# A linear-attention block with v repeated over head rows by DMA and head sums in column tiles

### Which function is being tuned?

```
def step(s, rkvw):                       # s: b, head, k, d
    r_t, k_t, v_t, w_t = rkvw
    a = k_t[:, :, :, None] * v_t[:, :, None, :]
    out = einsum('bhk,bhkd->bhd', r_t, u * a + s)
    return (a + w_t[:, :, :, None] * s, out)
att = scan over the 64 tokens
att = (att - mean(att)) * rsqrt(var(att) + 1e-5)   # over the 8 columns d of a head
x = x + (att * gn_w + gn_b) * silu(x_g @ Wg.T) @ Wo.T
```

### Which lines change?

A partition of v, of the output of the recurrence and of what follows up to Wo is now ordered (d, head) rather than (head, d): Wv, Wg, Wo, gn_w and gn_b are permuted once at the start. The rows of one column d of v are then 16 neighbouring partitions, and SyncE issues 16 DMAs a group, SBUF to SBUF, each of which writes 16 rows of v to 128 partitions of a scan buffer. There are four scan buffers in place of two. VectorE multiplies by k in place. The sum over rows gives 32 output rows for each of the four columns of a round, and each goes to its own 32 partitions of PSUM, with a weight of 32 columns in place of 128. The diff shows in this order: SyncE's transfers and where they are issued, ScalarE's state column, TensorE's repeat and sums, and VectorE's product with k.

```diff
+            def spread_v(j, first=False):
+                sp.wait_ge(*taken(j, "v"))
...
+                    for d in range(RD):
+                        at = place_of(d0 + d)
+                        rows_of_d = vT[at:at + P // S0, c].rearrange("h b t -> h (b t)")
+                        sp.dma_start(scan[r][:, d].rearrange("p b t -> p (b t)"),
+                                     rows_of_d[:, None, :].to_broadcast([P // S0, S0, NB * SEG]))\
+                            .then_inc(v_spread[r], 16)
...
                 next_mask1(i)
+                spread_v(i + 1)
                 next_x(i + 1)
...
-                if r >= 2:
-                    act.wait_ge(sig["p_used"], nth(j, "p_used", r - 1))
-                act.activation(scan[r % 2][:, :, :, 0], s0[:, c, :, d0:d0 + RD].rearrange("p b d -> p d b"), ACT.Copy)\
+                act.wait_ge(v_spread[r], (j + 1) * 16 * RD)
+                act.activation(scan[r][:, :, :, 0], s0[:, c, :, d0:d0 + RD].rearrange("p b d -> p d b"), ACT.Copy)\
...
-            def y_rep(j, r):
-                c, d0 = ROUNDS[r]
-                pe.wait_ge(*taken(j, "v"))
-                for k in range(SCANS):
-                    pe.wait_ge(*spare(j, "vrep", r, k))
-                    for e in range(DD):
-                        ins = pe.matmul(bank("vrep", r, k)[:, e * T:(e + 1) * T], rep[:, d0 + k * DD + e], vT[:, c],
-                                        start=True, stop=True)
-                    ins.then_inc(fills("vrep", r, k), 1)
             def y_col(j, r):
...
+                pe.wait_ge(sig["p"], nth(j, "p", (r + 1) * SCANS))
                 for d in range(RD):
-                    if d % DD == 0:
-                        pe.wait_ge(sig["p"], nth(j, "p", r * SCANS + d // DD + 1))
-                    ins = pe.matmul(bank("att")[:, chunk_cols(c)], pick[:, d0 + d], scan[r % 2][:, d, :, 0:L],
-                                    start=d0 + d == 0, stop=d0 + d == S0 - 1)
+                    rows_of_d = slice(d * P // RD, (d + 1) * P // RD)
+                    ins = pe.matmul(bank("att")[rows_of_d, chunk_cols(c)], pick[:, d0 // RD], scan[r][:, d, :, 0:L],
+                                    start=d0 == 0, stop=d0 == S0 - RD)
...
-                    dve.wait_ge(*full(j, "vrep", r, k))
-                    dve.tensor_tensor(scan[r % 2][:, k * DD:(k + 1) * DD, :, 1:],
-                                      bank("vrep", r, k)[:].rearrange("p (d b t) -> p d b t", d=DD, b=NB),
-                                      by_seq(kT[:, c])[:, None].to_broadcast([P, DD, NB, L]), ALU.mult)\
-                       .then_inc(drains("vrep", r, k), 1)
+                    kv = scan[r][:, k * DD:(k + 1) * DD, :, 1:]
+                    dve.tensor_tensor(kv, kv, by_seq(kT[:, c])[:, None].to_broadcast([P, DD, NB, L]), ALU.mult)\
+                       .then_inc(sig["expanded"], 1)
```

More of the change, by code:

```diff
@@ L66 @@
 NORMS = {"x": 4, "y": 2}
-CONSTS_BUILT = 63
+CONSTS_BUILT = 45
 FIXED = {"y_bonus": VRING[0], "x_half1": SRING[0], "x_half2": SRING[0], "x_half3": SRING[0]}
@@ L154, in psum_plan @@
         elif kind == "y_rep":
-            for k in range(RD // DD):
-                take("vrep", int(part), k, bank=VRING[k % len(VRING)])
+            pass
         elif kind == "y_col":
@@ L175 @@
     "gate_tanh": 1, "state_row": len(ROUNDS), "scanned": len(ROUNDS) * SCANS, "p": len(ROUNDS) * SCANS,
-    "p_used": len(ROUNDS) - 1, "ruk": C, "square": 1, "rstd_att": 1, "affine_att": 1, "gated": 1, "ffn_mix": 2 * C,
+    "p_used": len(ROUNDS) - 1, "expanded": len(ROUNDS) * SCANS, "ruk": C, "square": 1, "rstd_att": 1, "affine_att": 1, "gated": 1, "ffn_mix": 2 * C,
     "x2": 1, "kk_squared": 1, "resid": 5, "mask_rows": 1,
@@ L197, in build @@
         ident = sb("ident", [P, P])
-        head8 = sb("head8", [P, P])
         mean8 = sb("mean8", [P, P])
-        rep = sb("rep", [P, S0, P])
-        pick = sb("pick", [P, S0, P])
-        rowsel = sb("rowsel", [P, S0])
+        headsum = sb("headsum", [P, P])
+        pick = sb("pick", [P, S0 // RD, 2 * P // S0])
+        same_head = sb("same_head", [P, P // S0])
         kv8 = sb("kv8", [64, KVH])
@@ L227, in build @@
         colnames = ["L0_xattn_ln1_w", "L0_xattn_ln1_b", "L0_xattn_ln2_w", "L0_xattn_ln2_b", "L0_xattn_maa_x",
-                    "L0_xattn_time_decay", "L0_xattn_faaaa", "L0_xattn_gn_w", "L0_xattn_gn_b", "L0_xattn_ffn_maa_k",
+                    "L0_xattn_time_decay", "L0_xattn_faaaa", "L0_xattn_ffn_maa_k",
                     "L0_xattn_ffn_maa_r", "L2_xattn_ln1_w", "L2_xattn_ln1_b", "L2_xattn_q_b", "L2_xattn_k_b",
@@ L236, in build @@
             VROWS += size
-        VCOLS = VROWS + 2 * C
+        VCOLS = VROWS + 4 * C
         staged = sb("staged", [VROWS, P])
         staged_kv = sb("staged_kv", [C, 2 * P])
+        staged_gn, placed_gn = (sb(n, [2 * C, P]) for n in ("staged_gn", "placed_gn"))
         vec = sb("vec", [P, VCOLS])
@@ L248, in build @@
         bq1, bk1 = vec_of("bq1")[0:64], vec_of("bk1")[0:64]
-        kv3_b = vec[:, VROWS:VCOLS].rearrange("p (k c) -> p c k", k=2)
+        kv3_b = vec[:, VROWS:VROWS + 2 * C].rearrange("p (k c) -> p c k", k=2)
+        for k, n in enumerate(("L0_xattn_gn_w", "L0_xattn_gn_b")):
+            cols[n] = vec[:, VROWS + (2 + k) * C:VROWS + (3 + k) * C]
         bq1s = sb("bq1s", [64, GROUPS])
@@ L283, in build @@
         x5 = {"w": x5_w, "k": x5_k, "v": x5_v, "r": mix, "g": x5_w}
-        kT, vT, rT, gT = (sb(n, [P, C, T]) for n in ("kT", "vT", "rT", "gT"))
+        kT, rT, gT = (sb(n, [P, C, T]) for n in ("kT", "rT", "gT"))
+        vT = sb("vT", [P, C, NB, SEG])
         decay = sb("decay", [P, C, DD, NB, SEG])
-        scan = [sb(f"scan{k}", [P, RD, NB, SEG]) for k in range(2)]
+        scan = [sb(f"scan{k}", [P, RD, NB, SEG]) for k in range(len(ROUNDS))]
         t1, t1g = (scan[0][:, k].rearrange("p b t -> p (b t)")[:, 0:T] for k in range(2))
@@ L292, in build @@
         bonv = sx
-        rr_tok = vT[:, :, :].rearrange("p c t -> p (c t)").rearrange("p (n e) -> p n e", e=E)
+        rr_tok = vT[:, :, :, :].rearrange("p c b t -> p (c b t)")[:, 0:NP * E].rearrange("p (n e) -> p n e", e=E)
         kkT = kT
@@ L316, in build @@
         sizes = {"keyT": C * NB * LK3, "oT": C * T, "kblk": 2 * 2 * CH * LK3}
-        arena = sb("arena", [P, max(sum(sizes.values()), MI * T, 8 * C * E)])
+        arena = sb("arena", [P, max(sum(sizes.values()), MI * T, 9 * C * E)])
         keyT = arena[:, 0:sizes["keyT"]].rearrange("p (c b n) -> p c b n", c=C, b=NB)
@@ L324, in build @@
         hT = arena[:, 0:MI * T].rearrange("p (m t) -> p m t", m=MI)
+        natural_wo = arena[:, 8 * C * E:9 * C * E].rearrange("p (c e) -> p c e", c=C)
         natural = {w: arena[:, j * C * E:(j + 1) * C * E].rearrange("p (c e) -> p c e", c=C)
@@ L337, in build @@
         stored = sem("stored")
+        v_spread = [sem(f"v_spread{r}") for r in range(len(ROUNDS))]
         filled = [sem(f"filled{b}") for b in range(8)]
@@ L424, in keys, with place_of @@
             return keyT[:, c].rearrange("p b n -> p (b n)")[:, 0:NB * n]
+        def place_of(d):
+            return d % RD * (2 * P // S0) + d // RD * (P // S0)
         first_loads, late_loads = [], []
@@ L443, in build @@
         for w in turned:
-            load(natural[w], A(0, w).rearrange(chunks, p=P))
+            if w in ("Wv", "Wg"):
+                by_place = A(0, w).rearrange("(c h d) n -> d h c n", c=C, d=S0)
+                for d in range(S0):
+                    at = place_of(d)
+                    load(natural[w][at:at + P // S0], by_place[d])
+            else:
+                load(natural_wo if w == "Wo" else natural[w], A(0, w).rearrange(chunks, p=P))
         load(maa_w1[:], A(0, "maa_w1").rearrange(chunks, p=P))
@@ L452, in build @@
             load_vec(n, v)
+        for k, n in enumerate(("gn_w", "gn_b")):
+            load(staged_gn[k * C:(k + 1) * C], A(0, n).rearrange("(c p) -> c p", p=P))
         load_vec("stack", A(0, "maa_stack").rearrange("f e -> (f e)"))
@@ L541, in next_mask1 @@
                     load_mask1(j + 1, b)
+            def spread_v(j, first=False):
+                sp.wait_ge(*taken(j, "v"))
+                for r, (c, d0) in enumerate(ROUNDS):
+                    if not first and r < len(ROUNDS) - 1:
+                        sp.wait_ge(sig["p_used"], nth(j - 1, "p_used", r + 1))
+                    elif not first:
+                        sp.wait_ge(*full(j - 1, "att"))
+                    for d in range(RD):
[4 more added lines that the diff above has]
+                            .then_inc(v_spread[r], 16)
             def store(j):
@@ L559, in _ @@
             next_rows(0)
+            spread_v(0, first=True)
             next_x(0)
@@ L568, in _ @@
             next_mask1(NT - 2)
+            spread_v(NT - 1)
             store(NT - 2)
@@ L593, in _ @@
                                     pattern=[[-1, P]], channel_multiplier=1))
-            band(head8[:].rearrange("p (h k) -> p h k", k=S0), [[S0, P // S0], [0, S0]], S0)
```

(65 more changed lines are left out.)

### What does the profiler show before the change?

The page is one execution under the profiler, slowest core; times in us unless marked ns, Lnnn a source line. Parts: engine busy times, 40 slices in busy tenths (PEclk is TensorE's granted clock), DMA queues, the critical chain, the costliest instruction groups (busy, mean ns, idle before and its releaser), DMA issues.

```text
span 2698.2 us, 44296 instructions
## 1 busy us (share of the span) xinstructions
PE 2402.1 (89%) x15363; PEld 1656.6 (61%) x15363; DVE 1345.8 (50%) x2579; ACT 1191.0 (44%) x2428; POOL 837.5 (31%) x659
## 2 busy tenths in 40 slices
PE   4698998989989899998999989898998999989878
PEld 3466665665667566675666657666675666657645
DVE  1564454546545464454645545464454645545443
ACT  2244544435444444444444444444444444444343
POOL 4242241323313332142422423233132422423222
PEclk8899999999999999999999999999999999999999
DMA  6000000000000000000000000000000000000000
GB/s 172 13 5 5 17 5 17 1 5 17 5 17 1 13 9 5 17 5 13 5 5 17 5 17 1 13 9 5 17 5 13 5 5 17 5 17 1 5 1 5
DMA packets 82349, 34.75 MB, mean 13 GB/s; under 512 B 61668, under 2 KB 81416, under 8 KB 82184
## 3 DMA queue, kind: packets, MB, share of 16 engines
q1 hardware_dynamic: 80564, 30.85, 4.5%
q10 hardware_dynamic: 1620, 1.27, 0.2%
HBM read 27.91 MB, written 4.19 MB: 12 GB/s over the span
## 4 chain that ended last, share of the span: by engine, by line
PE 48%; issue 27%; DVE 17%; ACT 4%; POOL 4%; DVEq 0%; POOLq 0%; ACTq 0%
PE bank L1001 18%; PE bank L1339 5%; DVE mx L1601 4%; PE bank L1260 3%; PE bank L1054 3%; DVE scan L1540 3%; PE bank L1222 3%; DVE probs L1605 3%; PE bank L1149 2%; PE bank L1372 2%; PE bank L1104 2%; DVE scan L1533 2%; PE bank L1282 2%; POOL b_tok L631 1%; DVE sx L1480 1%
## 5 line engine op out<-in xcount | busy, mean ns | idle before, releaser
L671 POOL TENSOR_TENSOR arena<-arena,head 128x512 f32<-128x512 f32 (+1 forms) x224 | 351.9, 1597 | 666.3 <-ACT arena L746 372.2
L867 ACT ACTIVATE probs<-probs 128x512 f32<-128x512 f32 x320 | 201.4, 629 | 358.4 <-DVE probs L1605 358.4
L1601 DVE TENSOR_REDUCE mx<-bank 128x8 f32<-128x512 f32 (+1 forms) x320 | 219.3, 685 | 135.3 <-PE bank L1222 81.5
L1149 PEld LDWEIGHTS bank<-ident,probs 128*128 128x128 f32 x1280 | 144.4, 141 | 196.2 <-issue 103.1
L746 ACT ACTIVATE probsT<-bank 128x512 f32<-128x512 f32 x320 | 189.0, 591 | 166.7 <-PE bank L1149 165.5
L1605 DVE TENSOR_TENSOR probs<-bank,mx 128x512 f32<-128x512 f32 x320 | 221.2, 691 | 19.1
L1592 DVE TENSOR_TENSOR b_tok<-bank,b_tok 128x512 f32<-128x512 f32 x64 | 44.2, 691 | 372.6 <-PE bank L1339 278.1
L1149 PE MATMUL bank<-ident,probs 128*128 128x128 f32 x1280 | 203.5, 282 | 24.0 <-DVE o_tok L1620 23.9
L646 POOL TENSOR_TENSOR scan<-scan,rT 128x512 f32<-128x512 f32 x128 | 188.9, 1495 | 111.3 <-DVE scan L1540 111.3
L1260 PE MATMUL bank<-arena,qT 128*64 128x512 f32 x768 | 207.1, 618 | 0.0
L1540 DVE TENSOR_TENSOR_SCAN scan<-decay,scan 128x520 f32<-128x520 f32 x128 | 183.7, 1474 | 0.0
(11 more groups left out here) (224 smaller groups left out, 4542.1 us busy)
## 6 DMA issues: line engine op xcount, KB each, us to landing
Kaug<-in_mask_Bx1xSxS_ff SPq DMA_DIRECT2D x64, 128.0 KB, 2.7
x_tok<-in_x SPq DMA_DIRECT2D x16, 256.0 KB, 2.7
ctx_tok<-in_ctx SPq DMA_DIRECT2D x16, 256.0 KB, 2.7
out<-b_tok SPq DMA_DIRECT2D x16, 256.0 KB, 2.2
m_w<-in_L_xattn_mlp_w SPq DMA_DIRECT2D x2, 1024.0 KB
fc_w<-in_L_xattn_fc_w SPq DMA_DIRECT2D x1, 1024.0 KB
proj_w<-in_L_xattn_proj_w SPq DMA_DIRECT2D x1, 1024.0 KB
crow<-in_ctx SPq DMA_DIRECT2D x32, 4.0 KB
```

Source lines behind the costliest of these rows:

```text
L671: pool.tensor_tensor(dst, src[:, None, :].to_broadcast([P, CH, n_keys]), head16[:, :, None].to_broadcast([P, CH, n_keys]), ALU.mult)\
L867: act.activation(slot, slot, ACT.Exp).then_inc(sig[f"exp{layer}"], 1)
L1149: ins = pe.transpose(bank("T", layer, n)[:, m * P:(m + 1) * P], probs[n % 3][:, m * P:(m + 1) * P], ident[:])
L1601: dve.tensor_reduce(top, scores, AX, ALU.max).then_inc(sig["vector_step_x"], own_x.one())
```

### How long did it take before?

| | |
|---|---|
| median of the runs | 2706.7 us |
| profiled execution: time, span | 2700.05 us, 2698.2 us |
| granted clock of TensorE, mean | 0.978 of full speed |
| busy: PE, DVE, ACT, POOL | 2402.1 (89%), 1345.8 (50%), 1191.0 (44%), 837.5 us (31%) |
| weight loads (PEld, overlap PE) | 1656.6 us (61%) |
| chain that ended last | PE 48%, issue 27%, DVE 17%, ACT 4%, POOL 4% |
| idle time of DVE before the products with k | 122.5 us, 113.4 of it ended by ScalarE's state column |
| 128 KB loads during the loop, issue to landing | 2.7 us |

### What was expected?

It took VectorE's chain of waits in the second attention, not TensorE, to bound the kernel. 4 - 1 + 0.5 - 1 = 2.5 us a group, 40 us in all, gave 2745 us, 8 times in 10 between 2670 and 2795.

### Faster or slower?

Change in run time: +3.5%.

The kernel after takes 2797.9 us, the median of four runs (2783.7 to 2815.5), against 2706.8 us for the kernel before, the median of four; the ratio on record is 1.0346, with a 95% interval of 1.0314 to 1.0379. The profiled execution is the fastest of its four; it has a span of 2781.9 us against 2698.2 us, and a mean granted clock of TensorE of 0.929 against 0.978.

A forecast was written before the change was run, and what follows sets the result against it.

The forecast's parts named there:

- 4 us for products with k that meet GpSimd: Second attention, VectorE: about half of the eight all-SBUF products with k meet GpSimd and slow down, about 4 us a group.
- 1 us for scans that meet it less: Second attention, VectorE: scans now meet GpSimd less and give back perhaps 1 us a group.
- 0.5 us for the clock: TensorE at cproj: shorter bursts leave longer gaps, after which matmuls run slower; 0.5 us a group.
- 1 us for the work taken off TensorE: Second attention: of the removed repeats and shortened sums, perhaps 1 us a group leaves the path.
- nothing for the arrival of v: Transfers of repeated v before its first use: expected to land in time, so no term in the sum.
- some 8 us between its copy and its first use, enough for four transfers: Repeated v: four transfers fit before first use if they land like table loads, in 2.7 us, and issue is quick.

### Why was the prediction wrong?

**The direction held, for the most part by another route.** The forecast was 2745 us, with a range up to 2795 us; 2797.9 us were measured, just outside. The sum was 2.5 us a group of sequences: 4 us for products with k that meet GpSimd, less 1 us for scans that meet it less, 0.5 us for the clock, less 1 us for the work taken off TensorE, and nothing for the arrival of v. The traces show 5.6 us, and the largest part of them is the term put at nothing. So that the kernel became slower, as forecast, is in good part luck.

**The main cause.** The repeat of v by DMA, with the product out of SBUF that comes with it, costs the time: with v repeated by TensorE into PSUM again, and row order, column tiles and four buffers as in the kernel after, the kernel took 2715.2 us. As the change was built, the largest piece is a wait. ScalarE waits for the fourth transfer of the first round, the first state column of a group comes 5.05 us after the transposes ahead of it in place of 1.84 us, and VectorE's chain starts 3.2 us late in each of the groups; that is 3.2 of the 5.6 us. Taking this wait away was not enough. With v computed earlier the kernel took 2806.4 us, and with v earlier and TensorE kept busy by matmuls that nobody reads 2759.2 us, because VectorE's instructions with both operands in SBUF, the products with k first of all, then met GpSimd. Only with the product's first operand in PSUM as well did it come to 2717.8 us. From the transposes to the end of VectorE's last scan a group took 27.5 us before and 31.2 us after, 31.4 us with v earlier and TensorE kept busy, and 28.5 us with the operand in PSUM as well. So wait and collision stand in for each other, and either holds VectorE back by about 3 us.

**The step that failed: "some 8 us between its copy and its first use, enough for four transfers".** In the kernel before, 8.8 us lie between the end of TensorE's product for v and the first state column; from the end of ScalarE's copy of v, which has the decay's exponentials ahead of it, they are 3.8 us. The 8 us fit the first of these and not the second, which the step names. In the trace after, v is copied at 1007.2 us, and the first use could have come at 1011.0 us, 1.84 us behind the transposes at 1009.12: that is under 4 us. In them SyncE issues four transfers 0.64 to 0.74 us apart, and the fourth takes 4.8 us to land and not the 2.7 us of the loads. The prediction's term for it was zero; it measured 3.2 us a group.

**The collision with GpSimd, 4 us less 1 us, was mis-sized for this kernel.** The kernel after shows only a little of it, as the late start had moved the first round past GpSimd's first key blocks: VectorE's stretch from the first state column to the last scan grew by 0.5 us. In it the pair of products takes 2.59 us in the last round and 1.29 us in the three others, the product of r, bonus weight and k takes 2.38 us a pair in place of 0.85 us, and the scans gave back 2.0 us a group, not 1 us. The mechanism was right. In the kernel with v repeated by TensorE, changing only this operand from PSUM to SBUF brought 54 us, 3.4 us a group: in its trace three of the four pairs, and not half of them, meet GpSimd and take 3.1 us more, the scans take 1.0 us less, and the product of r, bonus weight and k, which the forecast left out, takes 0.8 us more. And in the kernel with transfers, v early and TensorE filled, changing the operand to PSUM took 41 us away. The Trainium skill states it in "SBUF — State Buffer", section "Who interferes with whom": a VectorE instruction with two SBUF inputs contends with a GpSimd instruction that reads SBUF, and one with at most one SBUF input does not, outside the 2-port performance modes. The traces agree: beside the same GpSimd multiplications the pair took 1.29 us with an operand in PSUM and 2.21 to 2.45 us without.

**The clock, 0.5 us, was too small.** From cproj to proj a group lost 1.3 us: the eight matmuls of cproj took 3.11 us in place of 2.61 us (means of 15 groups), the 32 of fc 7.55 us in place of 7.12 us, and 0.5 us more passed from the transposes of the fourth norm to fc. In the group looked at the granted clock was 0.50 of full speed over cproj, behind 3.26 us of idle TensorE, and 0.83 over fc, behind the 1.77 us that TensorE stood idle once the shorter sums were done. The mean granted clock fell from 0.978 to 0.929. Matmuls that nobody reads, put back in the place of the removed ones, raised it to 0.964 and brought that stretch back to within 0.2 us of the kernel before; the kernel took 2769.6 us, 28 us less by the medians. That the shorter sums are what lets the clock fall there is not shown: with v repeated by TensorE and the shorter sums kept, the stretch lost 1.1 us, but with the product's operand moved to SBUF in that kernel only 0.1 us.

**What held.** TensorE's removed work was off the path. The sums fell from 126.3 to 48.5 us and 122.9 us of repeats went away, and hardly a stretch became shorter by them: in the second attention VectorE runs from product to scan to row maximum, and from the end of cproj to the transposes of the fourth norm, which wait for the norm, a group took 3.5 us in place of 3.6 us. The 1 us of gain that the forecast allowed was not seen there.

**What stays open.** Of the rest of the 5.6 us, 1.2 us lie in the first attention, where nothing was changed. Half of them vanished in each kernel that has instructions for TensorE in the repeat's segments again, but that stretch as a whole took from 0.5 us less to 2.3 us more than before in the other kernels; the cause was not tested. Nor was that of the 0.6 us gained from proj to the second MLP.

### What carries over to other kernels?

Before work is taken from an engine, read whose pieces the chain of waits has in that stretch: TensorE, busy 89% of the span, did not set the end of this one. When a matmul's result is replaced by a transfer, two things move with it: the time of its arrival, to be counted from the end of the copy that feeds it, with the issue of each transfer and the landing of the last; and the place of the operand, from PSUM to SBUF, where VectorE and GpSimd got in each other's way here. When one wait is removed, look at what it had kept apart.

### What did the runs show of the hardware?

Adding work to TensorE made a kernel faster: 896 matmul instructions whose results nobody reads (231 us of PE's time) brought 2797.9 us down to 2769.6 us (medians of four runs), as the granted clock rose from 0.929 to 0.964; part of the gain lies in a stretch where the clock is not shown to be the cause.

A transfer of 130 KB within SBUF, from 16 partitions to 128, took a median of 3.9 us from issue to landing with others in the queue, 4.8 us for the fourth of a group, against 2.6 us for the 128 KB loads of the mask in the same kernel.

Scans and three-operand products of VectorE with their operands in SBUF collide with GpSimd as the plain products do. In the kernel before, a scan took 1.21 to 1.23 us when GpSimd stood still at its start and 1.49 to 2.33 us when GpSimd was at work. The product of r, bonus weight and k took 0.45 to 0.47 us each in the first case there, and 1.20 to 1.39 us in the kernel after, where GpSimd was at work each time. GpSimd pays too: its four key multiplications took 4.04 to 4.05 us beside a product with an operand in PSUM, and 4.49 us beside one without.
